# Message passing with experts on one core: the selects of the first sweep, the last dense quad and the split of the GNN weight change places

### What does this kernel compute?

```python
def reference(x, src, dst, edge_weight, wg, gate_w, gate_b, w1, b1, w2, b2):   # 2048 nodes x 512, 32768 edges
    h = layernorm(x) @ wg.T
    x = x + segment_sum(edge_weight[:, None] * h[dst], src)   # edges: src receives; dst is skewed to low numbers
    t = layernorm(x)
    gate = softmax(t @ gate_w + gate_b)                       # 8 experts, the best 2, renormalised
    return x + sum_e combine_e * (gelu(t @ w1_e + b1_e) @ w2_e + b2_e)
```

### What was edited?

In the first stage, VectorE makes all picks for the ranks before it splits the GNN weight, and TensorE sums the ranks of part TWO before it waits for that split. In each unit of the first sweep VectorE makes the selects for the next unit first, then the dense steps. One batch of places moves from unit 4 to unit 3 and one from 9 to 8, so part HOT is complete one unit earlier. `make_ratio` goes ahead of its unit's `add_messages`. The two halves of the last dense quad are taken after the scaling of the first rows of the second sweep, on ScalarE and on VectorE; ScalarE's small weight splits come after its last dense step.

```diff
--- before.py
+++ after.py
@@ -94,7 +94,7 @@
 def batches_in(u):
 
     def done(v):
-        return len(SIZES[ONE]) + min(v * 6 // 5, len(BATCH) - len(SIZES[ONE]))
+        return len(SIZES[ONE]) + min((v * 6 + 1) // 5, len(BATCH) - len(SIZES[ONE]))
     return range(done(u), done(u + 1))
 
 
@@ -600,15 +600,16 @@
                 for s in steps_in(u):
                     hot_step(s)
                 for s in steps_in(u - 1):
-                    if s % GT[HOT] == GT[HOT] - 1:
+                    if s % GT[HOT] == GT[HOT] - 1 and s != STEPS - 1:
                         hot_high(s // GT[HOT])
-                if u == NB - 2:
-                    split_hi(s_small, 96, gws[:, 0, :, :], gw_in[:, :, :])
-                    split_hi(s_small, 96, b2s[:, :], b2_in[:, :])
+            split_hi(s_small, 96, gws[:, 0, :, :], gw_in[:, :, :])
+            split_hi(s_small, 96, b2s[:, :], b2_in[:, :])
             split_hi(s_w1, 16 * KD, w1s[:, 0, :, :], w1_in)
             a.wait_ge(ratio_made, 1)
+            a.wait_ge(hot_used, STEPS - 2)
             for sub in range(2):
                 times_ratio(NB, sub)
+            hot_high(NB // TI - 1)
             split_hi(s_w2, 16, w2s[:, 0, :, :], w2_in)
 
             for p in range(NB + 3):
@@ -733,10 +734,10 @@
                     own(nc.vector.tensor_tensor(from_q[:, 0:C0[TWO]], from_q[:, 0:C0[TWO]], excluded[:, :], ALU.add))
                     nc.vector.scalar_tensor_tensor(field[:, :, 3, :], by_four(w_in[:, :]), SC_W, field[:, :, 2, :],
                                                    ALU.mult, ALU.subtract)
-                    for k in range(KD):
-                        v.wait_ge(wgT_hi, k + 1)
-                        nc.vector.scalar_tensor_tensor(wgT[:, 1, k, :], bank[WG_BANK[k]][:, :], SC_M, wgT[:, 0, k, :],
-                                                       ALU.mult, ALU.subtract).then_inc(wgT_split, 1)
+            for k in range(KD):
+                v.wait_ge(wgT_hi, k + 1)
+                nc.vector.scalar_tensor_tensor(wgT[:, 1, k, :], bank[WG_BANK[k]][:, :], SC_M, wgT[:, 0, k, :],
+                                               ALU.mult, ALU.subtract).then_inc(wgT_split, 1)
             v.wait_ge(ranks_summed, len(PARTS))
             rank = bank[SLOT_BANK][:, 0:T]
             own(nc.vector.tensor_copy(rank_i[:, :], rank))
@@ -881,14 +882,14 @@
             for k in batches_in(0):
                 places(k)
             for u in range(NB):
+                select(u + 1)
                 if u == HOT_FROM:
                     v.wait_ge(part_copied, 2)
                 for s in steps_in(u):
                     hot_step(s)
                 for s in steps_in(u - 2):
-                    if s % GT[HOT] == GT[HOT] - 1:
+                    if s % GT[HOT] == GT[HOT] - 1 and s != STEPS - 1:
                         hot_low(s // GT[HOT])
-                select(u + 1)
                 for k in batches_in(u + 1):
                     places(k)
                 if u == NB - 1:
@@ -896,11 +897,11 @@
                     split_low(1, gws[:, 1, :, :], gw_in[:, :, :], gws[:, 0, :, :])
                     split_low(2, b2s[low, :], b2_in[low, :], b2s[low, :])
                     split_low(3, w1s[:, 1, :, :], w1_in, w1s[:, 0, :, :])
+                if LAST[TWO] in batches_in(u - 2):
+                    make_ratio(TWO)
                 add_messages(u)
                 for i in nodes_in(u):
                     node(i)
-                if LAST[TWO] in batches_in(u - 2):
-                    make_ratio(TWO)
             v.wait_ge(sums_read, NB)
             all_stored(v)
 
@@ -932,6 +933,7 @@
                 v.wait_ge(sp_read, T * NB + 1)
             for sub in range(2):
                 fold(NB, sub)
+            hot_low(NB // TI - 1)
             select(NB + 1)
 
             def finish(p, bh):
@@ -1077,9 +1079,9 @@
             sum_ranks(HOT)
             for i in range(7, len(CHUNKS)):
                 sum_chunk(i)
+            sum_ranks(TWO)
             pe.wait_ge(wgT_split, KD)
             transpose_node(0)
-            sum_ranks(TWO)
 
             def move(k):
```

### What does the profiler show before the change?

How to read it: one execution, slowest core, us unless ns; L and a number is a source line. 1 busy time by engine, 2 the same in 40 slices (tenths; PEclk the granted TensorE clock), 3 DMA queues, 4 the chain that set the end, 5 groups by cost and what they waited for, 6 DMA issues and landing times.

```text
span 404.8 us, 7693 instructions
## 1 busy us (share of the span) xinstructions
PE 364.4 (90%) x2714; PEld 234.5 (58%) x2714; DVE 319.8 (79%) x847; ACT 261.0 (64%) x613; POOL 261.1 (65%) x311
## 2 busy tenths in 40 slices
PE   4859988899999599999795589999999999999975
PEld 4536553555566256666442267676676777777652
DVE  5887773985654597997665889999999999999872
ACT  5764857223111568679756688888888888888640
POOL 4834137777777547777778877777777777775000
PEclk9968999899999999999986999999999999999999
DMA  7900115778777646666995666777777777776001
GB/s 228 337 2 27 53 52 145 253 240 249 230 248 233 196 140 177 189 200 196 273 335 159 179 173 184 219 230 219 225 220 223 223 221 221 223 226 195 29 28 52
DMA packets 32454, 75.42 MB, mean 186 GB/s; under 512 B 10888, under 2 KB 10888, under 8 KB 32416
## 3 DMA queue, kind: packets, MB, share of 16 engines
q0 software_dynamic: 17920, 58.73, 48.8%
q1 hardware_dynamic: 14496, 16.20, 11.7%
HBM read 66.53 MB, written 8.39 MB: 185 GB/s over the span
## 4 chain that ended last, share of the span: by engine, by line
PE 43%; DVE 4%; ACT 2%; issue 1%; DVEq 0%
PE bank L1026 23%; PE bank L1140 14%; PE bank L1196 2%; PE bank L1226 2%; ACT ratio_rows L551 1%; PE bank L1210 1%; DVE w1s L874 1%; DVE w2s L874 1%; ACT wg_in L641 1%; DVE result L942 0%; DVE wsel L830 0%; DVE xnT L951 0%; DVE plain_sel L827 0%; DVE acc L851 0%; DVE rows L846 0%
## 5 line engine op out<-in xcount | busy, mean ns | idle before, releaser
L461 POOL DMA_INDIRECT rows<-h_dram,at_i x224 | 235.0, 1049 | 80.4 <-issue 66.7
L1140 PE MATMUL bank<-rows,wsel 128*128 128x512 f16 x448 | 122.6, 392 | 13.9 <-DVE low_sel L833 7.0
L1140 PEld LDWEIGHTS bank<-rows,wsel 128*128 128x128 f16 x448 | 59.7, 137 | 53.2 <-issue 14.2
L551 ACT ACTIVATE ratio_rows<-rows,ratio 128x512 f16<-128x512 f16 x128 | 81.6, 718 | 0.1
L1026 PE MATMUL bank<-wgT,xnT 128*128 128x512 f16 x192 | 47.6, 401 | 1.8 <-DVE xnT L751 1.7
L1097 PE MATMUL bank<-sort_tiles 128*128 128x192 f16 (+1 forms) x256 | 45.1, 341 | 1.1 <-DVE sort_tiles L782 1.1
L1026 PE MATMUL bank<-xnT,w1s 128*128 128x128 f16 x768 | 45.4, 219 | 0.0
L1026 PE MATMUL bank<-w2s,sharedT 128*128 128x512 f16 x192 | 44.1, 379 | 0.9 <-DVE result L942 0.9
L1026 PEld LDWEIGHTS bank<-xnT,w1s 128*128 128x128 f16 x768 | 43.0, 98 | 0.0
L846 DVE TENSOR_TENSOR rows<-rows,ratio_rows 128x2048 f16<-128x2048 f16 x32 | 38.9, 1218 | 2.6 <-ACT ratio_rows L551 2.6
L1140 PE MATMUL bank<-rows,low_sel 128*128 128x512 f16 x96 | 37.9, 395 | 0.0
(11 more groups left out here) (170 smaller groups left out, 541.1 us busy)
## 6 DMA issues: line engine op xcount, KB each, us to landing
out_dram<-result SPq DMA_DIRECT2D x16, 256.0 KB
rows<-h_dram,at_i POOLq DMA_INDIRECT x224, 4.2
acc<-in_x_dram SPq DMA_DIRECT2D x3, 1024.0 KB, 9.8
h_dram<-result SPq DMA_DIRECT2D x8, 256.0 KB, 3.5
h_dram<-sharedT SPq DMA_DIRECT2D x7, 256.0 KB, 4.2
acc<-in_x_dram SPq DMA_DIRECT2D x2, 512.0 KB, 3.8
wg_in<-in_L_gnn_weight_dram SPq DMA_DIRECT2D x1, 1024.0 KB, 8.8
sort_tiles<-in_L_ffn_W_dram SPq DMA_DIRECT2D x4, 256.0 KB, 6.6
```

Source lines behind the costliest of these rows:

```text
L461: g.indirect_dma_start(row_tile(n, t), None, h_dram[0:EARLY * P if c == ONE else N, :], bass.IndirectOffsetOnAxis(ap=at_i[c][:, b, t:t + 1 ...
L551: last = nc.scalar.activation(ratio_rows[:, k % 2, t, :], row_tile(n, sub * TI + t)[:, 0:D], ACT.Copy, scale=ratio[c][:, b, sub * TI + t:s ...
L1140: last = nc.tensor.matmul(out_ap, left, right, start=(first and t == 0 and i == 0), stop=(t == m - 1 and i == len(terms) - 1))
```

### How fast was the old version?

| what | value |
|---|---|
| time, median of 3 | 406.13 us (405.28 to 406.3) |
| the profiled execution: time, span | 406.57 us, 404.8 us |
| busy: TensorE / VectorE / ScalarE / GpSimd | 364.4 / 319.8 / 261.0 / 261.1 us |
| TensorE's waits for `low_sel` (line 833) before the sums of line 1140 | 7.0 us, 3 times, longest 4.1 |
| GpSimd in 170 to 200 us: indirect DMAs busy, with 0.30 us between them | 22.99 of 30 us |
| units of the first sweep begin on TensorE | 178.75, 185.63, 192.54, 200.33, 206.84 us |
| last `hot_step` on ScalarE ends | 200.28 us |
| 240 to 388 us: TensorE busy | 147.89 of 148 us, at granted clock 1.00 |

### What did the forecast say?

TensorE was taken as the pacing engine, apart from a few waits for VectorE; 1.5 + 4.1 - 1.5 + 2.15 + 0.8 + 1.7 + 2.3 - 1 = 10 us gave 396 us, range 391 to 402.5.

### What happened to the run time?

The edit saved 1.3% of the run time.

| | before | after |
|---|---|---|
| time, median | 405.72 us | 400.2 us (398.68 to 401.11) |
| ratio, 95% interval | | 0.9871 (0.9828 to 0.9915) |
| the profiled execution: time, span | 406.57 us, 404.8 us | 398.68 us, 396.9 us |
| TensorE's waits for selects in the first sweep | 7.0 us | none |
| first dense product of the second sweep (`h,adj` of unit 16) starts on TensorE | 210.72 us | 197.72 us |

The kernel is 5.5 us faster. The profiled execution of after is the fastest of its four; in the two traces the difference is 7.9 us.

What follows compares the result with a forecast made beforehand.

Steps and rivals of the forecast that it cites:

- The first stage: First stage: the four weight splits, 2.48 us on VectorE, leave the way to the ranks; 1.5 us won.
- The first sweep: First sweep: TensorE's select waits go (4.1, 2.15, 0.8 us), clock returns 1.7 us, a new wait costs 1.5 us.
- the new wait for ScalarE's first tiles: First sweep, first pair: ScalarE still starts dense steps behind the last node, so TensorE waits about 1.5 us.
- the clock's return: After both long waits of the first sweep: lowered clock worth 1.7 and 1.6 us; half counted, 1.7 us.
- The change of sweeps: Between sweeps: scaling and w1's split done before the last unit ends, leaving add, branch and one fold; 2.3 us less.
- The gathers: Second sweep: GpSimd's gathers gain only about 6 us, so later rows may land just late; 1 us taken off.
- The way to the other side: Eight dense units: selects delay ScalarE, TensorE waits for weighted tiles; 13.4 us lost against 11.5 won, 408 us; slower 0.05.

Runs made afterwards that it cites:

- the first four experiments: Changed kernel with part TWO's copy earlier, 397.34 us, or last dense quad back, 401.83 us; kernel before with only first stage changed, 404.41 us, or only selects first, 404.42 us.

### Why the prediction came out as it did

The main cause of what was measured: the change took all of TensorE's waits for selects (7.0 us) out of the first sweep and put it 13.0 us ahead at the end of that sweep in the trace, but GpSimd's gathers for the second sweep started only 7.5 us sooner (187.84 against 195.34 us) and set the pace until about 260 us, so that 7.9 us were left at the end, and 5.5 us between the medians. With six of these gathers left out (old rows in their place, all sums done as before) the kernel took 393.74 us instead of 400.2, and its trace ended 12.9 us before that of before.

The prediction was 396 us in a range of 391 to 402.5; 400.2 us lies in it, with 5.5 us won where 10 were forecast. Step by step, the gains as in the traces:

- **The first stage, 1.5 us forecast, 3.2 us in the trace.** The forecast counted the weight's split leaving the way to the ranks. It left out the clock: before, TensorE stood 3.08 us until 22.39 us, the clock fell to 0.50, 1.2 GHz, at about 24 us, and the first product of twelve matmuls took 5.30 us; after, the waits there were 0.89, 1.39 and 1.28 us, the clock stayed at 1.00, 2.4 GHz, and the product took 2.76 us. The Trainium skill, "TensorE: Matmul & The Clock Gate", section "What's actually happening", says that TensorE's clock is gated to one of these two rates by how busy the engine was of late; the rows agree on the two rates. Which activity decided is not shown: right before the product TensorE was busy 3.18 of 5.40 us before and only 2.13 of 5.60 us after, and the one long wait is what before had and after had not. A drop to 0.72 at 54 to 60 us gave part of it back. With the first stage alone changed the medians were 1.8 us apart, with an interval (0.9944 to 1.001) that takes in no gain at all.
- **The first sweep, 7.25 us forecast (4.1 - 1.5 + 2.15 + 0.8 + 1.7), 9.8 us in the trace.** The mechanism was right: the waits of 7.0 us are gone, and the new wait for ScalarE's first tiles is 1.06 us (1.5 forecast). Half of the clock's return, 1.7 of 3.3 us, was counted, in case the new wait lowered the clock again. In the trace of after it did not. In three of the four traces of other kernels with the same wait it did, at a cost of 1.5 us, and there half is about what was left. So 9.8 us holds 1.5 us of luck of this one execution. The forecast put the gain down to the selects and to part HOT together, rightly: with the selects first alone TensorE met a new wait of 3.18 us, for the last rows of h, and the kernel took 404.42 us against 406.17; with the batches moved too it took 401.81 against 405.61.
- **The change of sweeps, 2.3 us forecast, -0.1 us in the trace: this step failed.** It said that the scaling of the first rows would be done before the last unit ends. The split of the weights did get ahead, but the scaling could not, since the rows were not there: ScalarE waited 4.24 us for them, and TensorE 5.41 us instead of 5.29. Two things kept the rows away: their gathers started 7.5 us sooner where TensorE was 13.0, and the fourth one's rows took 7.96 us to land (median 4.0) while the DMA engines were busy to 0.99. No run took one of the two away alone.
- **The gathers, -1 us forecast, -5.0 us in the trace (12.9 to 7.9): this term was mis-sized.** The forecast saw that GpSimd would gain about 6 us and TensorE more, and still charged 1 us for the difference. GpSimd had no slack to catch up with: it issues gathers back to back, and with the longer ones among them the first 48 took 68.2 us, 11.4 us for the eight of a unit, where TensorE needs 10.72 us. So in the first six units of the second sweep it is the slower of the two and its head start shrinks. It was as slow before (68.7 us), but there its first gather was 15.4 us ahead of TensorE's first dense product of that sweep (195.34 and 210.72 us), and ScalarE did not wait for rows; after, it was only 9.9 us ahead (187.84 and 197.72 us). At the 49th gather GpSimd was 7.9 us sooner than before, and so was the end. With the copy of the row numbers put ahead of a dense step on ScalarE, which let GpSimd start at 186.35 us, the kernel took 397.34 us. With only the selects put first, TensorE was 5.9 us ahead at the end of the first sweep, the first gather 0.85 us, and the end 0.3 us.
- **The way to the other side,** ScalarE falling behind by the selects in each unit, did not come about: TensorE waited for its weighted tiles once, 1.06 us at the first pair. (The forecast counted eight units with dense steps; units 5 to 13 have them, which is nine.)

Sum in the traces: 3.2 + 9.8 - 0.1 - 5.0 = 7.9 us. Of the 2.4 us between this and the difference of the medians, 5.5 us, the traced execution of after being the fastest of four takes 1.5 (398.68 against 400.2), and that of before being above its median 0.9 (406.57 against 405.72). Beside the first four experiments 19 executions of before ran from 403.15 to 408.24 us. The fall of the clock that some traces have and others have not, 1.5 us, is one part of such a spread; the rest stays open. So the point forecast was 4 us low, and that 400.2 us is inside the range is partly luck: the first stage and the first sweep won 4.2 us more in the trace than forecast, the gathers and the change of sweeps 6.4 us less. Putting the last dense quad back gave 401.83 us, so nothing shows that taking it late cost time; whether it gains anything is within the noise.

### What carries over to other kernels?

Before forecasting that a stage moves forward whole, find every queue that runs back to back through it, and measure its own lead at the first item of that stage: the smaller lead is the one that arrives. Measure its pace, too, over many items: 48 gathers at 1.42 us each were slower than TensorE, where the usual 1.25 us would have been faster. A queue whose gaps are only its own issue time (here 0.30 of every 1.25 us) looks idle for a quarter of its time and has no slack at all. When a wait is removed from an in-order list, look for what else stood behind the same cause: here the selects alone handed part of the wait to the last rows of h (4.08 us before, 3.18 us then). And compare several traces before a gain of the clock is counted: the same wait lowered it in some executions and not in others.

### What did the runs show of the hardware?

The clock can turn a short delay into one of twice its size: the same twelve matmuls started 2.6 us later and took 5.30 us at a granted clock of 0.50, against 2.76 us at 1.00, and ended 5.1 us later. Waits of 3.08, 4.08 and 2.15 us of TensorE were followed by 0.50, 0.57 and 0.62. A wait of about 1 us went either way. In the first sweep one of 1.05 to 1.08 us left the clock at 1.00 in two traces and was followed by 0.50 in three. In the first stage one of 1.07 us left it at 1.00 before, and one of 1.09 us at the same place was followed by 0.72 after, where the product of twelve matmuls next to it took 4.17 us.

A gather's issue on GpSimd mostly took 0.95 us, but 2.01 us at 197.50 and 1.90 us at 218.70, each time while VectorE split a weight held in SBUF. The same is seen with the folds, each of which adds two SBUF tiles of 128x2048 in 1.2 us. All ten issues of over 1.4 us from 186 to 330 us in after overlap one of these two kinds, eight of them a fold (1.41 to 1.87 us). The timeline of after:

```profile
196.40 2.29 DVE L875 SCALAR_TENSOR_TENSOR w1s<-sort_tiles,w1s 128x2048 f16<-128x2048 f32 x1
...
197.50 2.01 POOL L461 DMA_INDIRECT rows<-h_dram,at_i  x1 [0.30 <-issue]
...
217.50 2.29 DVE L875 SCALAR_TENSOR_TENSOR w2s<-sort_tiles,w2s 128x2048 f16<-128x2048 f32 x1
...
218.70 1.90 POOL L461 DMA_INDIRECT rows<-h_dram,at_i  x1 [0.30 <-issue]
...
221.91 1.22 DVE L847 TENSOR_TENSOR rows<-rows,ratio_rows 128x2048 f16<-128x2048 f16 x1
222.16 1.78 POOL L461 DMA_INDIRECT rows<-h_dram,at_i  x1 [0.30 <-issue]
```

The Trainium skill, "SBUF — State Buffer", section "SBUF: two separate sides", describes a port pair shared by VectorE and GpSimd that one of them holds for a whole instruction; the rows fit that, but no run here took the splits or the folds away to show it. With GpSimd's queue setting the pace, such delays, 0.5 to 1 us each, are on the path: they are in the chain of after from 211.23 us on, and they sum to 6.5 of the 8 us or so by which the first 48 gathers took longer than 48 times 1.25 us.
